# A fused block with selective scan and experts: some dBu products on VectorE, expert tiles every seven slots, list entries of 64 bytes, and a plan with longer slots

## The chip, the cores and the metric

The kernel runs on the eight cores of one Trainium2 chip. Each core takes two of the sixteen sequences, 4096 tokens, and computes them alone. The metric is the device time of the slowest core in microseconds. The profile is of one execution, on core 0 of it. Engines are called PE (TensorE), ACT (ScalarE), DVE (VectorE), POOL (GpSimd) and SP (SyncE).

## The reference, cut to what matters

```python
xn = layernorm(x)                                  # x: (16, 2048, 1024) float32
# attention branch: selective scan with 16 states for each of 1024 channels
u, v = split(xn @ in_proj_w.T + in_proj_b)
delta = softplus(u @ delta_proj_w.T)
Bmat = (u @ b_proj_w.T + b_proj_b).reshape(B, L, 8, 16)
u_conv = silu(causal_conv4(u) + conv_b)
dA  = exp(delta[..., None] * A)                    # A = -exp(a_log)
dBu = (delta * u_conv)[..., None] * repeat(Bmat, 128)
h_t = dA_t * h_{t-1} + dBu_t ;  y_t = sum_n h_t * c_param
attn = y * silu(v)
# feed-forward branch: shared part, and 2 of 8 experts for each token
shared = swiglu(xn @ w_shared_in) @ w_shared_out
probs = softmax(xn @ w_gate + gate_bias); top 2 of 8
hid = swiglu(xn @ w1_shared)                       # one hid for all experts
routed = sum_e wdense[:, e] * (hid @ w2[e])
out = x + attn + shared + routed
```

## The kernel before, in words

The 4096 tokens of a core are cut into 8 chunks of 512. States are laid out as 128 partitions (32 channels by 4 states) by 512 tokens, so a chunk has 128 scans, and the kernel 1024, numbered k. Scan k stands in slot k of an order written out by hand: every engine goes through the slots in a loop over `q` and issues in each slot its share of the scan work and then the items that a planner put there.

The scan work is a pipeline over three engines. ACT's `exp_of` (L884) writes dA of scan k into PSUM (`pA`, a ring of 3). POOL's `dbu_of` (L1356) multiplies `rep` (delta times u of 32 channels, each repeated four times) by `brep` (B, repeated) into `dbu`, a ring of 5 (`R_DB`). DVE's `scan_of` (L1062) makes `h` (a ring of 8). PE's `y_of` (L1510) sums every four scans with the output parameters into `pY`, and DVE's `z` (L1288) gates sixteen of them. POOL runs three slots ahead of the scan. The semaphore `s_dbu` counts POOL's products: scans, the reloads of `rep` and `brep` by SP's queue, and ACT's store of B wait for it.

The planner `build_plan` sorts the items that PE does by a wanted slot (`wanted_items`), gives each a length of `PE_US / SLOT_US` slots, and sets what follows on the other engines behind it. Its names are: `v`, `u`, `si`, `dl`, `cv`, `bp` for the products by weight columns, `ou` for the output product (shared part and z together), `hd` for the hidden layer of the experts, `gt` and `rk` for the gate and the rank of each token in its expert, `xe` and `em` for the transposes and the two half products of one expert tile. `st`/`s`/`m`, `vt`/`v` and `ct`/`cv`/`du` are what ACT, DVE and POOL do with their results.

The experts work on lists. For each chunk DVE's gate steps find two experts per token, and POOL scatters an entry (weight, token number) for each choice to its place in the list `lst` in HBM (`sc`, L1423). When all chunks are ranked, `ent` (L1444) gathers the list of 71 tiles of 128 entries, and `lt` (PE) and `tk` (DVE) turn it into indices. Then come the tiles e = 0 to 70: POOL gathers the hidden rows (`gth`, L1455) and the expert's weights where they change (`w2`, L1463), PE multiplies, ACT scales (L1025), and POOL adds the result to the output rows by a DMA that accumulates (`eadd`: one DMA of the whole tile, L1477, for e below `E_IN`; two halves, L1481, from `E_IN` on). Chunks 5 to 7 also add their shared output by accumulating DMAs (`add`, L1434). Adds to the same output half wait for one another's landing.

```python
    for e in range(NB):
        t = E0 + E_STEP * e
        if e >= E_IN:
            t = NSCAN + 3 + 3.4 * (e - E_IN)
```

So tile e is wanted in slot 688 + 8e, and tiles 41 to 70 behind the last scan.

Of the kernel before, what the change touches and what calls it, by code (L numbers as in the profile page):

```python
# [16 lines left out]
D = 1024  # L17
# [8 lines left out]
R_DB = 5  # L26
# [20 lines left out]
SLOT_US = 1.6  # L47
# [469 lines left out]
def pack_inputs(inp):  # L517
# [74 lines left out]
    lst = np.zeros((LROWS, 128, 2), f)  # L592
# [6 lines left out]
def build():  # L599
# [13 lines left out]
    lst0_h, zero_h = din("lst0", [LROWS, 128, 2]), din("zero", [128, D])  # L613
# [7 lines left out]
    lst_h = dint("lst", [LROWS * 128, 2], F32)  # L621
# [5 lines left out]
    s_scan s_exp s_dbu  # L627
# [6 lines left out]
    with ExitStack() as ctx:  # L634
# [55 lines left out]
        gw = T("gw", [128, 2, 2, 4, 2], F32)  # L690
# [14 lines left out]
        ent = xtok[:, 0, 640:896]  # L705
# [30 lines left out]
        with nc.Block("prog") as blk:  # L736
            @blk.sync
            def _(s):
# [12 lines left out]
                for slot, key in SP_L:  # L751
# [42 lines left out]
                    elif kind == "br":  # L794
                        n = key[1]
                        c, g = divmod(n, 8)
                        if n >= 2:
                            s.wait_ge(S.s_dbu, 16 * (n - 1))
# [59 lines left out]
            def _(sc):  # L858
# [38 lines left out]
                for q in range(Q0, Q1):  # L897
# [4 lines left out]
                    for key in ACT_AT.get(q, []):  # L902
# [88 lines left out]
                        elif kind == "bst":  # L991
                            c = key[1]
                            sc.wait_ge(S.ac_bp, c + 1)
                            if c > 1:
                                sc.wait_ge(S.s_dbu, 128 * (c - 1))
# [33 lines left out]
            def _(v):  # L1029
                def setup():  # L1030
# [15 lines left out]
                    v.memset(ones[:], 1.0).then_inc(S.dv_set, 1)  # L1046

# [3 lines left out]
                def scan_of(k):  # L1051
# [6 lines left out]
                    if c % 4 and k % 4 == 0:  # L1058
                        v.wait_ge(S.ac_stt, STT_POS[k // 4 - 32])
                    v.wait_ge(S.s_exp, k + 1)  # L1060
                    v.wait_ge(S.s_dbu, k + 1)
                    v.tensor_tensor_scan(h[:, k % R_H, :], pA[:, k % R_DA, :], dbu[:, k % R_DB, :],  # L1062
                                         0.0 if c % 4 == 0 else state[:, si:si + 1],
                                         ALU.mult, ALU.add).then_inc(S.s_scan, 1)

                def gate_step(c, s):
# [272 lines left out]
            def _(g):  # L1339
# [19 lines left out]
                for q in range(Q0, Q1):  # L1359
# [127 lines left out]
            def _(t):  # L1487
# [39 lines left out]
                for q in range(Q0, Q1):  # L1527
                    if q >= 4 and q % 4 == 0 and q // 4 <= NSCAN // 4:
                        y_of(q // 4 - 1)
                    for key in PE_AT.get(q, []):  # L1530
# [133 lines left out]
```

## Time and profile before

| what | us |
|---|---|
| median of 3 timed runs (lowest, highest) | 2330.68 (2328.76, 2340.15) |
| the profiled execution's own time | 2344.13 |
| its span, core 0 (all cores: 2300.2 to 2342.5) | 2342.5 |
| busy: PE, DVE, ACT, POOL | 1629.6, 1597.9, 1210.6, 1708.6 |
| first scan, last scan's end | 118.1, 2098.3 |
| scans of chunks 0 to 3 | 271.5, 251.7, 241.4, 230.1 |
| scans of chunks 4 to 7 | 266.7, 240.4, 242.3, 236.1 |
| from the last scan to the end | 244.2 |

A chunk's figure is the time from its first scan to the first scan of the next one. The scans are one chain from 118.1 to 2098.3 us, 1.93 us each on the mean, and the tail behind them is a stretch of its own. "Busy" is the union of recorded durations; the records of DVE and POOL overlap by some 0.1 us from one instruction to the next. "DVE h L1062 <- POOL dbu L1356" means that DVE sat idle before a scan until POOL's product was done.

### The profile page before, as it was taken

To read this page: it belongs to the slowest core of one execution; us is meant where nothing else is said; L and a number is where in the kernel's file an instruction comes from. 1 tells how busy PE (TensorE), PEld (TensorE's weight loads), DVE (VectorE), ACT (ScalarE), POOL (GpSimd) and SP (SyncE) were. 2 spreads that over 40 slices of the span, in tenths; PEclk is the share of its full clock that TensorE was granted. 3 is DMA by queue.
4 is the path that set the end of the run, shared out by engine and by line. 5 is a ranking of instruction groups with operands and counts; after the bars stand their busy time and mean duration, and the time that the engine had idled before them with its cause. 6 is when DMAs were issued, how large, how long until landed. Compare 5 with 4: busy or idle time off the path is not lost.

```text
span 2342.5 us, 36659 instructions; the slowest of 8 cores (2300.2 to 2342.5 us)
## 1 busy us (share of the span) xinstructions
PE 1629.6 (70%) x8273; PEld 710.8 (30%) x8410; DVE 1597.9 (68%) x1855; ACT 1210.6 (52%) x2008; POOL 1708.6 (73%) x1569
## 2 busy tenths in 40 slices
PE   4336387795788578877679746976787777656675
PEld 2112132332243223332234212422333333222232
DVE  2159379895999599979598877867786768560000
ACT  3245265553656375547356634765567656442332
POOL 3367467684877487768578666989888989885686
PEclk9758699897999789999799868998999889768898
DMA  7898995888697868674957556776876678636887
GB/s 183 81 145 181 96 190 161 184 135 142 165 232 157 117 170 262 175 132 137 181 172 119 149 97 156 207 149 150 196 205 154 147 173 239 143 76 96 169 122 135
DMA packets 183570, 367.69 MB, mean 157 GB/s; under 512 B 29518, under 2 KB 47054, under 8 KB 182176
## 3 DMA queue, kind: packets, MB, share of 16 engines
q1 hardware_dynamic: 118432, 238.77, 40.1%
q0 software_dynamic: 53024, 112.94, 30.8%
q10 hardware_dynamic: 11904, 13.63, 2.5%
q8 instruction: 77, 1.26, 0.2%
q14 instruction: 133, 1.09, 0.2%
HBM read 436.22 MB, written 116.99 MB: 236 GB/s over the span
## 4 chain that ended last, share of the span: by engine, by line
DMA 29%; issue 20%; DVE 15%; POOL 15%; PE 10%; ACT 4%; SPq 3%; another core or an unknown queue 2%; DVEq 1%; POOLq 1%; ACTq 0%
POOL dbu L1356 10%; DVE h L1062 10%; DMA out<-xtok,xf 9%; DMA ost<-x 5%; PE pG L1517 5%; DMA ring<-wsb 5%; DMA out<-ost 3%; DMA dud<-du 3%; DMA w1s<-w2b,xf 1%; ACT pA L884 1%; SPq L841 1%; PE pG L1608 1%; DMA wsb<-wst 1%; POOL du L1403 1%
## 5 line engine op out<-in xcount | busy, mean ns | idle before, releaser
L1356 POOL TENSOR_TENSOR dbu<-rep,brep 128x512 bf16<-128x512 bf16 x1024 | 1189.5, 1250 | 335.4 <-DVE h L1062 302.6
L884 ACT ACTIVATE pA<-rep,acol 128x512 f32<-128x512 bf16 x1024 | 705.0, 690 | 791.4 <-DVE h L1062 765.8
L1062 DVE TENSOR_TENSOR_SCAN h<-pA,state,dbu 128x512 bf16<-128x512 f32 x768 | 948.1, 1267 | 176.6 <-POOL dbu L1356 167.7
L1517 PE MATMUL pG<-xnT,ring 128*128 128x512 bf16 x1536 | 393.9, 407 | 120.2 <-DMA ring<-wsb 93.7
L1647 PE MATMUL pG<-w1s,xn 128*128 128x512 bf16 x1091 | 298.6, 425 | 123.3 <-DMA w1s<-w2b,xf 78.0
L1062 DVE TENSOR_TENSOR_SCAN h<-pA,dbu 128x512 bf16<-128x512 f32 x256 | 302.5, 1206 | 53.8 <-POOL dbu L1356 52.1
L1510 PE MATMUL pY<-h,csel 128*32 128x512 bf16 x1024 | 109.2, 415 | 211.4 <-DVE h L1062 210.0
L1517 PEld LDWEIGHTS pG<-xnT,ring 128*128 128x128 bf16 x1536 | 150.2, 103 | 323.0 <-issue 189.3
L1647 PEld LDWEIGHTS pG<-w1s,xn 128*128 128x128 bf16 x1136 | 114.7, 106 | 280.5 <-issue 191.5
L895 ACT ACTIVATE tt<-pG 128x512 f32<-128x512 f32 x256 | 148.1, 581 | 83.0 <-PE pG L1523 48.3
L1025 ACT ACTIVATE xtok<-pG,xf 128x512 f32<-128x512 f32 x142 | 96.2, 678 | 146.0 <-PE pG L1647 127.8
L1618 PE MATMUL pG<-ring,smid 128*128 128x512 bf16 x495 | 128.3, 402 | 34.0 <-DVE z L1288 15.6
L1584 PE MATMUL pG<-u,wdl 128*128 128x512 bf16 x496 | 123.4, 397 | 38.8 <-DVE ost L1316 24.3
L1608 PE MATMUL pG<-w1s,xf 128*128 128x512 bf16 x484 | 127.2, 406 | 33.3 <-DVE ost L1316 20.3
L1608 PE MATMUL pG<-w1s,xnT 128*128 128x512 bf16 x493 | 125.1, 397 | 14.6 <-DVE du L1272 4.7
L1481 POOL DMA_INDIRECT out<-xtok,xf x60 | 94.7, 1578 | 51.8 <-issue 23.6
L1517 PE MATMUL pG<-xnT,win 128*128 128x512 bf16 x512 | 121.7, 388 | 5.9 <-DVE s_t L1295 1.8
L1510 PEld LDWEIGHTS pY<-h,csel 128*32 128x32 bf16 x1024 | 29.0, 93 | 303.9 <-issue 300.4
L1316 DVE SCALAR_TENSOR_TENSOR ost<-pG,ost 128x512 f32<-128x512 f32 x40 | 26.8, 670 | 109.3 <-DMA ost<-x 106.5
L1403 POOL TENSOR_TENSOR du<-du,dlt 128x512 bf16<-128x512 bf16 x56 | 66.8, 1192 | 43.6 <-DVE du L1272 43.4
L1463 POOL DMA_INDIRECT w1s<-w2b,xf x71 | 74.5, 1049 | 17.2 <-issue 12.3
L1455 POOL DMA_INDIRECT hrow<-hid,xf x71 | 71.9, 1013 | 18.1 <-issue 13.9
(136 smaller groups left out, 1727.2 us busy)
## 6 DMA issues: line engine op xcount, KB each, us to landing
rep<-dud SPq DMA_DIRECT2D x256, 256.0 KB
ring<-wsb SPq DMA_DIRECT2D x256, 256.0 KB
brep<-bd SPq DMA_DIRECT2D x64, 512.0 KB
xtok<-x SPq DMA_DIRECT2D x32, 512.0 KB
w2b<-w POOLq DMA_DIRECT2D x32, 512.0 KB
ost<-x SPq DMA_DIRECT2D x40, 256.0 KB, 8.2
out<-ost SPq DMA_DIRECT2D x40, 256.0 KB, 5.4
dud<-du SPq DMA_DIRECT2D x64, 128.0 KB
```

The costliest lines, as they stand in the source:

```text
L884: sc.activation(pA[:, k % R_DA, :], rep[:, rr % R_REP, 0, :], AF.Exp, scale=acol[:, col:col + 1]).then_inc(S.s_exp, 1)
L895: sc.activation(tt[:, n % 2, :], bank(item), AF.Tanh, scale=0.5).then_inc(sem, 1)
L1025: sc.activation(eout[:, c % 2, TC * hh:TC * (hh + 1)], bank(key), AF.Copy, scale=wrow[:, c:c + 1]).then_inc(S.ac_em, 1)
L1062: v.tensor_tensor_scan(h[:, k % R_H, :], pA[:, k % R_DA, :], dbu[:, k % R_DB, :], 0.0 if c % 4 == 0 else state[:, si:si + 1], ALU.mult, AL ...
L1356: g.tensor_tensor(dbu[:, k % R_DB, :], rep[:, rr % R_REP, 1, :], brep[:, n % 2, ng, :], ALU.mult).then_inc(S.s_dbu, 1)
L1481: g.indirect_dma_start(out_h.rearrange("t (a f) -> (t a) f", a=2), off(toki[:, hh, c:c + 1]), eout[:, c % 2, TC * hh:TC * (hh + 1)], None, ...
L1510: ins = t.matmul(pY[32 * j:32 * j + 32, :], csel[:, (4 * gg + j) * 4 + ng, :], h[:, (4 * i + j) % R_H, :], start=(ng == 0), stop=(ng == 3) ...
L1517: ins = t.matmul(bank, lhs[:, 128 * kc:128 * (kc + 1)], xnT[:, c % 2, :, kc, :], start=(kc == 0), stop=(kc == 7))
L1584: ins = t.matmul(bank, wdl[:, g, kc, :], u[:, kc, 3:3 + TC], start=(kc == 0), stop=(kc == 7))
L1608: ins = t.matmul(bank, tile_of(4 * c + i)[:, kc, :], w1[:, 2 * hh + ab, kc, :], start=(kc == 0), stop=(kc == 7))
L1618: t.matmul(bank, smid[:, kc, 128 * i:128 * (i + 1)], ring[:, n % R_PC, TC * (kc % 2):TC * (kc % 2 + 1)], start=(kc == 0), stop=(kc == 7))
L1647: ins = t.matmul(bank, hidT[:, c % 2, 128 * kc:128 * (kc + 1)], w2s[:, c % 2, m0:m0 + TC], start=(kc == 0), stop=(kc == 7))
```

## The change: what it does

Four parts, of which the last two act through the planner.
- An entry of the list has 16 floats (`LENT`) instead of 2: entry, initial copy and gathered rows are eight times as long, and what is used stays in the first two. The entries `gw` have one buffer instead of two, so a chunk's gate step 14 waits for the scatters of the chunk before.
- From scan 640 on, in chunks 5 to 7, every sixth dBu is made by DVE, two slots ahead of its scan, and counted by a semaphore of its own (`s_dbv`). POOL leaves these out.
- Expert tiles are wanted every seven slots instead of eight, and 47 of them between the scans instead of 41.
- The planner takes a slot for 1.75 us instead of 1.6.

```diff
+LENT = 16
-E_STEP = 8
-E_IN = 41
+E_STEP = 7
+E_IN = 47
+V_EVERY = 6
+V_FIRST = 128 * 5
-SLOT_US = 1.6
+SLOT_US = 1.75
...
+def dbu_on_vector(k):
+    return k >= V_FIRST and k % V_EVERY == V_EVERY - 1
+
+
+DBV_N = [0]
+for _k in range(NSCAN):
+    DBV_N.append(DBV_N[-1] + dbu_on_vector(_k))
+
+
+def dbu_done(k):
+
+    waits = [("s_dbu", k - DBV_N[k])]
+    if DBV_N[k]:
+        waits.append(("s_dbv", DBV_N[k]))
+    return waits
...
-    lst = np.zeros((LROWS, 128, 2), f)
+    lst = np.zeros((LROWS, 128, LENT), f)
...
-        gw = T("gw", [128, 2, 2, 4, 2], F32)
+        gw = T("gw", [128, 2, 4, LENT], F32)
...
-        ent = xtok[:, 0, 640:896]
+        ent = xtok[:].rearrange("p a b -> p (a b)")
...
-                            s.wait_ge(S.s_dbu, kk + 1)
+                            for nm, val in dbu_done(kk + 1):
+                                s.wait_ge(SEM[nm], val)
...
-                    v.wait_ge(S.s_dbu, k + 1)
+                    if dbu_on_vector(k):
+                        v.wait_ge(S.s_dbv, DBV_N[k + 1])
+                    else:
+                        v.wait_ge(S.s_dbu, k + 1 - DBV_N[k])
...
+                def dbu_of(k):
+                    c, si = divmod(k, 128)
+                    gg, r = divmod(si, 16)
+                    ng, j = divmod(r, 4)
+                    rr = 32 * c + 4 * gg + j
+                    n = 8 * c + gg
+                    v.wait_ge(brs[n % 2], 16 * (n // 2 + 1))
+                    v.wait_ge(rps[rr % R_REP], 16 * (rr // R_REP + 1))
+                    v.wait_ge(S.s_scan, k - R_DB + 1)
+                    v.tensor_tensor(dbu[:, k % R_DB, :], rep[:, rr % R_REP, 1, :], brep[:, n % 2, ng, :],
+                                    ALU.mult).then_inc(S.s_dbv, 1)
...
-                        if c >= 2:
-                            v.wait_ge(scs[par], 128 * (c // 2))
-                        ins = v.reciprocal(gw[:, par, 0, :, 0], gs[:])
+                        if c >= 1:
+                            v.wait_ge(scs[1 - par], 128 * ((c + 1) // 2))
+                        ins = v.reciprocal(gw[:, 0, :, 0], gs[:])
...
                     if 0 <= q < NSCAN:
+                        if q + 2 < NSCAN and dbu_on_vector(q + 2):
+                            dbu_of(q + 2)
                         scan_of(q)
...
-                    if 0 <= q + 3 < NSCAN:
+                    if 0 <= q + 3 < NSCAN and not dbu_on_vector(q + 3):
                         dbu_of(q + 3)
```

DVE in the last quarter of chunk 7, before. L1062 is the scan, `v_s` and `z` are items of the plan.

```order
L1288 SCALAR_TENSOR_TENSOR z<-pY,v_s 128x512
L1062 SCALAR_TENSOR_TENSOR h<-pA,state,dbu 128x512
L1279 SCALAR_TENSOR_TENSOR v_s<-tt,pG 128x512
L1062 SCALAR_TENSOR_TENSOR h<-pA,state,dbu 128x512 x15
L1288 SCALAR_TENSOR_TENSOR z<-pY,v_s 128x512
L1062 SCALAR_TENSOR_TENSOR h<-pA,state,dbu 128x512 x2
```

DVE at the same place now; L1089 is the scan, L1102 the dBu.

```order
L1089 SCALAR_TENSOR_TENSOR h<-pA,state,dbu 128x512 x6
L1320 SCALAR_TENSOR_TENSOR v_s<-tt,pG 128x512
L1102 TENSOR_TENSOR dbu<-rep,brep 128x512
L1089 SCALAR_TENSOR_TENSOR h<-pA,state,dbu 128x512
L1329 SCALAR_TENSOR_TENSOR z<-pY,v_s 128x512
L1089 SCALAR_TENSOR_TENSOR h<-pA,state,dbu 128x512 x5
L1102 TENSOR_TENSOR dbu<-rep,brep 128x512
L1089 SCALAR_TENSOR_TENSOR h<-pA,state,dbu 128x512 x6
```

A dBu stands ahead of every sixth scan in DVE's own order.

POOL near the end of chunk 7, before: L1356 is the dBu, L1463 the weight gather, L1477 the expert add of a whole tile, L1455 the gather of hidden rows, L1434 the add of the shared output, L1481 the expert add of a half.

```order
L1356 TENSOR_TENSOR dbu<-rep,brep 128x512 x6
L1463 DMA w1s<-w2b,xf 128x8192
L1356 TENSOR_TENSOR dbu<-rep,brep 128x512 x2
L1477 DMA out<-xtok,xf 4224x1024
L1356 TENSOR_TENSOR dbu<-rep,brep 128x512 x2
L1455 DMA hrow<-hid,xf 128x512 x2
L1434 DMA out<-ost 128x512
L1455 DMA hrow<-hid,xf 128x512
L1434 DMA out<-ost 128x512
L1455 DMA hrow<-hid,xf 128x512
L1481 DMA out<-xtok,xf 8448x512
L1463 DMA w1s<-w2b,xf 128x8192
```

POOL at the same place now: L1397 is the dBu, L1505 the weight gather, L1519 the add of a whole tile, L1497 the gather of hidden rows, L1476 the add of the shared output.

```order
L1519 DMA out<-xtok,xf 4224x1024
L1397 TENSOR_TENSOR dbu<-rep,brep 128x512 x3
L1505 DMA w1s<-w2b,xf 128x8192
L1397 TENSOR_TENSOR dbu<-rep,brep 128x512
L1497 DMA hrow<-hid,xf 128x512
L1519 DMA out<-xtok,xf 4224x1024
L1497 DMA hrow<-hid,xf 128x512
L1505 DMA w1s<-w2b,xf 128x8192
L1519 DMA out<-xtok,xf 4224x1024
L1476 DMA out<-ost 128x512
L1497 DMA hrow<-hid,xf 128x512
L1476 DMA out<-ost 128x512
```

Where eight dBu stood between two expert adds there are now three or four, and two whole adds stand behind the last dBu, where none stood.

## Rows read from the trace of the kernel before

**Rows 1.** Busy time by stretch: chunks 5, 6, 7 and the tail.
```profile
core 0: us, PE busy (x) PEld busy (x) DVE busy (x) ACT busy (x) POOL busy (x), PEclk, DMA share, GB/s
...
1379.50:1619.90 240.40, 175.01 (x861) 76.59 (x875) 187.68 (x187) 140.40 (x245) 198.79 (x176) 0.88 0.64 152
1619.90:1862.20 242.30, 188.84 (x977) 83.50 (x993) 178.26 (x168) 152.58 (x265) 216.10 (x191) 0.94 0.72 176
1862.20:2098.30 236.10, 165.24 (x814) 72.61 (x826) 174.56 (x161) 129.85 (x198) 213.43 (x187) 0.83 0.69 163
2098.30:2342.50 244.20, 151.66 (x773) 71.14 (x788) 0.69 (x1) 72.36 (x94) 157.64 (x121) 0.85 0.75 128
```

**Rows 2.** What L1316 of DVE waited for, whole span: us, times.
```profile
  DMA ost<-x: 106.5, 9
```

**Rows 3.** Waits of chunk 5, then 6, then 7: us, times, longest.
```profile
DVE h L1062 <- POOL dbu L1356: 44.2, 26, 8.0
...
POOL xtok L1444 <- DMA lst<-gw,pidx: 10.7, 1, 10.7
...
DVE h L1062 <- POOL dbu L1356: 62.6, 39, 7.4
...
POOL out L1434 <- DMA out<-xtok,xf: 9.8, 3, 6.8
...
DVE h L1062 <- POOL dbu L1356: 61.4, 41, 6.6
```

**Rows 4.** Groups of POOL in chunk 6: count | busy us, mean ns | idle before.
```profile
L1356 POOL TENSOR_TENSOR dbu<-rep,brep 128x512 bf16<-128x512 bf16 x129 | 156.8, 1497 | 0.6
L1477 POOL DMA_INDIRECT out<-xtok,xf x15 | 24.4, 1624 | 9.1 <-DMA out<-xtok,xf 4.8 <-DVE h L1062 2.2 <-issue 2.0
L1455 POOL DMA_INDIRECT hrow<-hid,xf x16 | 16.1, 1005 | 3.0 <-issue 2.1 <-DVE h L1062 0.8 <-ACT xtok L1025 0.2
L1463 POOL DMA_INDIRECT w1s<-w2b,xf x15 | 15.7, 1046 | 3.0 <-issue 2.7 <-DVE h L1062 0.3
```

**Rows 5.** Timeline of POOL in chunk 5: start us, us, what.
```profile
1418.87 8.91 POOL L1356 TENSOR_TENSOR dbu<-rep,brep 128x512 bf16<-128x512 bf16 x8
```

**Rows 6.** Timeline of POOL in the tail.
```profile
2228.04 1.06 POOL L1463 DMA_INDIRECT w1s<-w2b,xf  x1 [0.31 <-DMA out<-xtok,xf]
2229.40 1.58 POOL L1481 DMA_INDIRECT out<-xtok,xf  x1 [0.30 <-issue]
2231.29 1.02 POOL L1455 DMA_INDIRECT hrow<-hid,xf  x1 [0.30 <-issue]
...
2234.50 1.06 POOL L1463 DMA_INDIRECT w1s<-w2b,xf  x1 [0.31 <-issue]
```

**Rows 7.** Groups of DVE before the first scan.
```profile
L1038 DVE TENSOR_TENSOR z<-z,brow 128x512 f32<-128x512 f32 x1 | 0.7, 694 | 0.1
...
L1035 DVE CAST brow<-z 128x512 bf16<-128x512 f32 x1 | 0.4, 419 | 0.0
```

**Rows 8.** Two lines of DVE: duration ns min/median/max, first and last start.
```profile
L1077 DVE TENSOR_TENSOR gd<-gl,gm x8: 160/164/2216, 55.0 to 1314.5; 128x32 f32<-128x32 f32 x8
...
L1138 DVE TENSOR_TENSOR gu<-gp,oh x8: 165/186/531, 68.2 to 1337.8; 128x32 f32<-128x32 f32 x8
```

**Rows 9.** Timeline of DVE, end of chunk 4 and start of chunk 5.
```profile
1358.82 3.83 DVE L1192 TENSOR_TENSOR xtok<-xtok 128x568 f32<-128x568 f32 x1
...
1382.63 2.87 DVE L1203 SCALAR_TENSOR_TENSOR xf<-xtok 128x69 uint32<-128x69 f32 x1
...
1389.17 2.38 DVE L1210 TENSOR_TENSOR xtok<-xtok 128x8 f32<-128x8 f32 x1
```

**Rows 10.** Timeline of POOL beside the last of them.
```profile
1389.26 2.27 POOL L1356 TENSOR_TENSOR dbu<-rep,brep 128x512 bf16<-128x512 bf16 x2
```

**Rows 11.** DMA before the first scan: packets, then an issue, KB, us to landing.
```profile
DMA packets 7370, 15.65 MB, mean 133 GB/s; under 512 B 1044, under 2 KB 3131, under 8 KB 7349
...
lst<-lst SPq DMA_DIRECT2D x1, 264.0 KB, 12.3
```

More of the change, by code:

```diff
@@ L612, in build @@
     kset_h, kper_h, ktab_h = din("kset", [128, NSET]), din("kper", [128, NPER]), din("ktab", [128, NTAB])
[L613 removed]
+    lst0_h, zero_h = din("lst0", [LROWS, 128, LENT]), din("zero", [128, D])
     out_h = nc.dram_tensor("out", [NTOK + 128, D], F32, kind="ExternalOutput").ap()
@@ L620, in build @@
     hid_h = dint("hid", [NTOK + 128, 512], F32)
-    lst_h = dint("lst", [LROWS * 128, 2], F32)
+    lst_h = dint("lst", [LROWS * 128, LENT], F32)
     sem_names = """
@@ L626, in build @@
     sc0 sc1 hs0 hs1 s_ent gt0 gt1 wl0 wl1 s_ad0 s_ad1
-    s_scan s_exp s_dbu
+    s_scan s_exp s_dbu s_dbv
     pe_y pe_xt pe_u pe_bp pe_gt pe_rk pe_dl pe_cv pe_v pe_si pe_hd pe_ou pe_lt pe_xe pe_em
@@ L797, in _ @@
                         if n >= 2:
-                            s.wait_ge(S.s_dbu, 16 * (n - 1))
+                            for nm, val in dbu_done(16 * (n - 1)):
+                                s.wait_ge(SEM[nm], val)
                         s.wait_ge(S.s_bst, 16 * (c + 1))
@@ L835, in _ @@
                             s.wait_ge(S.s_exp, kk + 1)
-                            s.wait_ge(S.s_dbu, kk + 1)
+                            for nm, val in dbu_done(kk + 1):
+                                s.wait_ge(SEM[nm], val)
                         if j == 0:
@@ L994, in _ @@
                             if c > 1:
-                                sc.wait_ge(S.s_dbu, 128 * (c - 1))
+                                for nm, val in dbu_done(128 * (c - 1)):
+                                    sc.wait_ge(SEM[nm], val)
                             sc.dma_start(bd_h[c % 2], b_sb[:]).then_inc(S.s_bst, 16)
@@ L1046, in setup @@
                     v.memset(ones[:], 1.0).then_inc(S.dv_set, 1)
+                    v.memset(gw[:], 0.0).then_inc(S.dv_set, 1)
                 def bank(key):
@@ L1120, in gate_step @@
                         v.wait_ge(S.dv_g, G_POS[(c, 13)])
-                        if c >= 2:
-                            v.wait_ge(scs[par], 128 * (c // 2))
-                        ins = v.reciprocal(gw[:, par, 0, :, 0], gs[:])
+                        if c >= 1:
+                            v.wait_ge(scs[1 - par], 128 * ((c + 1) // 2))
+                        ins = v.reciprocal(gw[:, 0, :, 0], gs[:])
                     elif s == 15:
                         v.wait_ge(S.dv_g, G_POS[(c, 14)])
-                        ins = v.tensor_tensor(gw[:, par, 1, :, 0], gx[:, 32:36], gw[:, par, 0, :, 0],
+                        ins = v.tensor_tensor(gw[:, 1, :, 0], gx[:, 32:36], gw[:, 0, :, 0],
                                               ALU.mult)
@@ L1129, in gate_step @@
                         tk = kper[:, P_TK + 4 * c:P_TK + 4 * c + 4]
-                        ins = v.tensor_copy(gw[:, par, :, :, 1],
+                        ins = v.tensor_copy(gw[:, :, :, 1],
                                             tk.unsqueeze(1).broadcast_to([128, 2, 4]))
@@ L1421, in _ @@
                             if c == 0:
+                                g.wait_ge(S.dv_set, 7)
                                 g.wait_ge(S.s_lst, 16)
                             g.indirect_dma_start(lst_h[:, :], off(pidx[:, c % 2, k, i:i + 1]),
-                                                 gw[:, c % 2, k, i, :], None).then_inc(scs[c % 2], 16)
+                                                 gw[:, k, i, :], None).then_inc(scs[c % 2], 16)
                         elif kind == "add":
@@ L1628, in _ @@
                             t.wait_ge(S.s_ent, 16)
-                            pairs = ent[0:NB, :].rearrange("b (p k) -> b k p", k=2)
+                            pairs = ent[0:NB, :].rearrange("b (p k) -> b k p", k=LENT)
                             t.transpose(bank[:, 0:NB], pairs[:, 0, :], idf[0:NB, 0:NB])
```

## The prediction, on record before the changed kernel ran

> **What bounds the kernel now.** I read the stretches first, then what DVE waits for in the last chunks, then POOL's groups, then the tail. The cut at the chunk borders [rows 1] shows three regimes. In chunk 5 (1379.5 to 1619.9 us), chunk 6 (to 1862.2) and chunk 7 (to 2098.3) POOL is the busiest engine: 198.8 of 240.4, 216.1 of 242.3, 213.4 of 236.1 us, with DVE at 187.7, 178.3 and 174.6. After the last scan comes a tail of 244.2 us, in which DVE does nothing and 30 expert tiles are finished. Chunks 0 to 4 are another regime, where DVE waits for `ost<-x` loads (106.5 us in nine waits, [rows 2]); the change touches them only by the plan.
>
> The reader is to see in the waits [rows 3] that in chunks 5 to 7 a scan's idle time is ended by the POOL's dBu: 44.2, 62.6 and 61.4 us. So the scans run there at POOL's pace, and POOL's own waits (10.7 us for the last list scatter in chunk 5, 9.8 us in chunk 6 for an expert add to land before a shared-output add) are passed on to DVE. What POOL does in chunk 6 is in [rows 4]: 129 dBu, and 15 or 16 of each of three indirect DMAs per expert tile (1.62, 1.00 and 1.05 us). A dBu costs POOL 8.91 / 8 = 1.11 us, start to start [rows 5]; its recorded durations overlap.
>
> In the tail POOL paces too. From one weight gather to the next it is 2234.50 - 2228.04 = 6.46 us [rows 6]: 1.06 + 1.58 + 1.02 + 1.58 us of issuing and four gaps of 0.30.
>
> **The sum, made against the profiled execution (2344.1 us; the median of the timed runs, 2330.7, is 13.4 lower, and I carry the difference over to it).**
>
> *dBu moved.* 64 of the last 384 dBu go to DVE, 21.3 a chunk. POOL loses 21.3 x 1.11 = 23.7 us a chunk. DVE gains them. No 128x512 product of 16-bit operands stands in DVE's rows; the nearest are the f32 product at 0.69 us and the cast into bf16 at 0.42 [rows 7]. I take 0.4, the nearer in bytes; 0.69 would add 6 us a chunk. The lower end is the 0.16 of a 32-element product [rows 8].
>
> *A lock between the two engines.* A DVE product with both inputs in SBUF takes 0.16 us, but it took 2.22 us once at the same size [rows 8], 2.38 for 8 elements and 2.87 for 69 [rows 9], each time when POOL worked without a pause: two dBu from 1389.26 [rows 10] cover the 8-element case to its end. Eleven such instructions of this core met a busy POOL, from 0.53 us [rows 8] to 3.83 for 568 elements [rows 9]; less their own time they waited 1.5 us on average. The other cases, where DVE sets the pace and POOL has just stopped, show none of it. The moved dBu is such an instruction, and behind it stand its scan and all of DVE; ACT's exponentials and PE's y wait for that scan. So a moved dBu is put at 0.4 + 1.5 = 1.9 us of DVE, 21.3 x 1.9 = 40 us a chunk, and at 0.3 us of POOL (6 us a chunk), which is held while DVE multiplies.
>
> The Trainium skill, "SBUF — State Buffer", section "Who interferes with whom", says that a DVE instruction with two SBUF inputs contends with a GpSimd instruction that reads SBUF, and the one that came second is blocked for the other's whole length; the trace agrees (2.38 us for 8 elements). By the Trainium skill, "VectorE: DVE Perf Modes", section "The perf-mode tier table", an all-bf16 tensor_tensor in SBUF runs at twice the f32 rate, which speaks for the lower of the two rows; with the table "(58 + FD/2)/0.96" of its errata section my estimate is 0.33 us, and the sum would fall by 1.5 us a chunk.
>
> *More tiles between the scans.* One tile costs POOL 1.62 + 1.00 + 1.05 = 3.7 us [rows 4]. The plan puts one more add in chunk 5, one in chunk 6 and three in chunk 7, moves two du products (1.1 us each) out of each of chunks 5 and 6 and three into chunk 7.
> - Chunk 5: POOL 198.8 - 23.7 + 3.7 - 2.2 = 176.6, and its 41.6 us of idle and 6 for the lock give 224. DVE 187.7 + 40 = 228. DVE is later: 228, so -12.
> - Chunk 6: POOL 216.1 - 23.7 + 3.7 - 2.2 = 193.9, its idle 26.2 and 6 give 226; DVE 178.3 + 40 = 218 and 3 of other waits. 226, so -16.
> - Chunk 7: POOL 213.4 - 23.7 + 11.1 + 3.3 = 204.1, idle 22.7 and 6 give 233; DVE 215. 233, so -3. In this chunk the planner is up to 21 slots behind and sends expert adds three to five slots apart; each must wait for the one before it to land.
>
> PE was busy 151.7 us in the tail for 30 tiles, so at most 5.1 us a tile [rows 1]: 165.2 + 15.3 = 180.5 of 233 in chunk 7 and 194 of 226 in chunk 6, beside the other engines.
>
> *Tail.* 24 tiles instead of 30: 6 x 6.46 = -38.8. But two whole adds now stand behind the last dBu, where none stood, and each waits for the one before: one wait of up to 6.8 us as in [rows 3] and its issue of 1.6 gives +8. So -31.
>
> *List entries of 64 bytes.* The first copy of the list grows from 264 KB to eight times that, 1848 KB more; at the mean of 133 GB/s before the first scan [rows 11] it is 13.9 us of transfers, in the queue ahead of loads of chunk 1 alone. The first products run meanwhile and I take 0; the upper end is 13.9. The scatters keep their 1.0 us of POOL. If the last of them lands sooner, up to the 10.7 us in chunk 5 [rows 3] can go; I take 0. The wait of the one `gw` buffer is for scatters issued 30 slots and more before: 0. SP's waits for both counters: 0, since DVE makes dBu k two slots ahead of scan k, at most one slot later than POOL did.
>
> *Longer slots in the plan.* PE items of chunks 1 to 5 move up by 1 to 5 slots, those of chunks 6 and 7 down by up to 15. I take 0 for it, and 15 us to either side, a seventh of the 106.5 us of [rows 2].
>
> Sum: -12 - 16 - 3 - 31 = -62 us, so 2282 for the profiled execution and 2269 for the median.
>
> **Rivals.**
> - *No lock worth speaking of.* When POOL is relieved it is the one that waits, DVE mostly finds it idle, and a moved dBu costs 0.4. Then chunk 5 is 176.6 + 41.6 = 218, chunk 6 is 220, chunk 7 is 227, the tail loses its full 38.8: -22 - 22 - 9 - 39 = -92, 2239. For it speaks that most of the eight executions of the products in [rows 8] took 0.16; against it, that POOL stays near 85% busy.
> - *Only the tail.* The scans don't get faster since each us that POOL saves comes back as a wait of DVE or of the crowded adds: -31, 2300. For it speaks that chunk 7 has 40 instead of 32 expert halves on PE and -3 in my own sum.
> - *The lock decides, slower.* A moved dBu in the order of DVE waits until POOL has filled its ring of five, as the 568-element case (3.83 us). Then DVE needs 540.5 + 64 x 3.83 + 11 of other waits = 797 in the three chunks, which took 718.8: +78, less 31 of the tail: +47, 2378. It decides from (718.8 + 31 - 540.5 - 11) / 64 = 3.1 us for each moved dBu; the average of the eleven is below that.
> - *The plan costs what the tail gives.* If the `ost<-x` waits of chunks 0 to 4 grow by half, +53, the sum is -9, 2322: no difference. Nothing in the rows points to it but their size.
>
> **How the numbers follow.** Chances: forecast 0.50 (own range 2245 to 2292), no lock 0.22, only the tail 0.16, slower by the lock 0.05, plan 0.07. The range of 8 in 10 takes the cases on both sides, less the copy's and the plan's ends beyond: 2228 to 2306. A measurement tells about 0.5% (12 us) from no change. Faster by more than that: the first three, less a hundredth, 0.87; within it 0.07; slower 0.06.
>
> **What would show it.** In the profile after: 47 whole expert adds and 48 halves, a tail of about 213 us with 6.46 us a tile; chunks 5, 6 and 7 at 228, 226 and 233 us; POOL's dBu fewer by 64 and its busy time near 177, 194 and 204; DVE's own dBu with a shortest time near 0.4 and a mean near 1.9 us, next to a dBu of POOL when long. It is wrong if DVE's dBu shows 0.4 throughout (the first rival), if scans in chunk 7 still wait 60 us for POOL's dBu (the second), if its mean is over 3 us (the third), or if scan 640 starts over 15 us away from 1379.5.

## The result, and the profile after

The changed kernel takes 2162.5 us (median of four runs, 2159.6 to 2164.6); the kernel before, in the runs beside it, 2329.7 (2324.1 to 2340.2). The ratio is 0.928 with a 95% interval of 0.924 to 0.931. Forecast were 2269 us and at best 2228: the sign was right, and the size missed by 106 us. In some executions the cores 0 to 3, or 4 to 7, show a lower granted clock and take some per cent longer: the ratios below are of undisturbed executions alone, the medians and ranges of all.

The head of the page after, span and busy time of each engine:

```profile
span 2162.7 us, 36854 instructions; the slowest of 8 cores (2132.2 to 2162.7 us)
## 1 busy us (share of the span) xinstructions
PE 1614.0 (75%) x8272; PEld 707.7 (33%) x8410; DVE 1672.0 (77%) x1920; ACT 1209.4 (56%) x2008; POOL 1629.4 (75%) x1499
```

Busy time by stretch of core 0 after: start, chunks 0 to 7, tail; columns as in [rows 1].

```profile
0.00:95.10 95.10, 48.00 (x257) 22.02 (x261) 27.71 (x64) 40.08 (x58) 40.24 (x44) 0.95 0.77 189
95.10:333.00 237.90, 153.01 (x758) 62.89 (x764) 189.56 (x224) 130.35 (x229) 183.86 (x187) 0.82 0.87 174
333.00:553.90 220.90, 180.21 (x917) 77.87 (x934) 206.04 (x245) 133.60 (x235) 175.14 (x170) 0.94 0.73 178
553.90:781.50 227.60, 184.47 (x954) 79.73 (x970) 208.16 (x253) 138.81 (x240) 175.16 (x172) 0.92 0.71 182
781.50:1002.00 220.50, 186.15 (x1001) 82.20 (x1016) 213.76 (x283) 136.88 (x211) 173.20 (x168) 0.93 0.58 185
1002.00:1228.60 226.60, 182.45 (x966) 79.04 (x981) 215.47 (x284) 136.74 (x239) 177.33 (x164) 0.91 0.54 175
1228.60:1469.50 240.90, 178.94 (x866) 76.99 (x878) 210.29 (x201) 139.74 (x245) 175.31 (x155) 0.86 0.60 162
1469.50:1708.50 239.00, 191.54 (x1006) 86.49 (x1021) 202.65 (x188) 154.00 (x267) 197.45 (x172) 0.92 0.74 182
1708.50:1948.70 240.20, 179.76 (x920) 80.22 (x938) 197.68 (x186) 139.47 (x214) 201.44 (x175) 0.88 0.72 168
1948.70:2162.70 214.00, 129.47 (x640) 60.20 (x650) 0.71 (x2) 59.77 (x78) 130.31 (x100) 0.83 0.73 128
```

Set against the page before, core 0 in both:

| stretch | before | after | difference | forecast |
|---|---|---|---|---|
| start | 118.1 | 95.1 | -23 | 0 |
| chunks 0 to 4 | 1261.4 | 1133.5 | -128 | 0 |
| chunks 5 to 7 | 718.8 | 720.1 | +1 | -31 |
| tail | 244.2 | 214.0 | -30 | -31 |
| span | 2342.5 | 2162.7 | -180 | -62 |

The start and chunks 0 to 4 give 151 of the 180 us. The forecast had put 0 there and spent nearly all its working on chunks 5 to 7, which did not move. The largest wait of DVE in chunks 0 to 4 disappears. These rows of after answer to [rows 2]; both are waits of the line that adds x to a shared output (L1316 before, L1357 now):

```profile
  PE pG L1665: 18.9, 5
  DMA ost<-x: 2.7, 2
```

106.5 us of waiting for loads of x became 2.7. The loads are the same, on the same queue. What changed about them is seen in the 45 us that follow the first of the seventh group of eight list scatters. Before (1242 to 1287 us), all packets and then queue 1, which carries the loads of `ring`, `ost` and `rep` (packets, MB, share of 16 engines):

```profile
DMA packets 2526, 4.51 MB, mean 100 GB/s; under 512 B 501, under 2 KB 683, under 8 KB 2520
...
q1 hardware_dynamic: 1931, 3.88, 67.4%
```

After, from the same scatter on (1108 to 1153 us):

```profile
DMA packets 3717, 6.65 MB, mean 148 GB/s; under 512 B 511, under 2 KB 895, under 8 KB 3710
...
q1 hardware_dynamic: 3022, 5.86, 41.3%
```

Queue 1's packets are of the same size, 2.0 KB on the mean. They occupied an engine for 0.674 x 16 x 45 / 1931 = 0.251 us each before and for 0.413 x 720 / 3022 = 0.098 us now. So in these 45 us a packet occupied its engine 2.6 times as long. On the other cores it is the same: from the first scatter of this group on, 0.20 to 0.38 us over the eight cores before, 0.10 on each now.

The start is shortened in the same way. Before the first scan, POOL's `du` waits until SP's queue has stored an earlier one; this row of before has none that answers to it in after:

```profile
POOL du L1403 <- DMA dud<-du: 23.1, 4, 8.8
```

Over the eight cores this wait is 16 to 26 us before, and absent on all of them now, which is the size of what the start gained.

### The profile page after: what moved, and what is told of

Its sections match the earlier page's. It is cut to its first block, busy times and chain, and to the rows that moved or that the text cites. A ratio compares the mean times of both kernels' runs of the same rounds, so it can differ in the third digit from the quotient of the medians.

```text
span 2162.7 us, 36854 instructions; the slowest of 8 cores (2132.2 to 2162.7 us)
## 1 busy us (share of the span) xinstructions
PE 1614.0 (75%) x8272; PEld 707.7 (33%) x8410; DVE 1672.0 (77%) x1920; ACT 1209.4 (56%) x2008; POOL 1629.4 (75%) x1499
## 3 DMA queue, kind: packets, MB, share of 16 engines
q0 software_dynamic: 53008, 113.91, 30.5%
## 4 chain that ended last, share of the span: by engine, by line
PE 23%; DMA 22%; issue 20%; DVE 18%; POOL 11%; ACT 4%; DVEq 1%; SPq 1%; POOLq 0%; ACTq 0%
DVE h L1089 11%; DMA out<-xtok,xf 8%; PE pG L1559 7%; POOL dbu L1397 7%; DMA ring<-wsb 5%; PE pG L1650 3%; PE pG L1689 3%; DMA out<-ost 3%; PE pG L1660 3%; DMA wsb<-wst 2%; DMA xtok<-x 2%; ACT pA L906 1%; PE pG L1626 1%; DMA w1s<-w2b,xf 1%; PE pG L1665 1%
## 5 line engine op out<-in xcount | busy, mean ns | idle before, releaser
L1397 POOL TENSOR_TENSOR dbu<-rep,brep 128x512 bf16<-128x512 bf16 x960 | 1118.9, 1217 | 251.6 <-DVE h L1089 234.0
L1089 DVE TENSOR_TENSOR_SCAN h<-pA,state,dbu 128x512 bf16<-128x512 f32 x768 | 946.0, 1265 | 82.3 <-POOL dbu L1397 77.5
L1089 DVE TENSOR_TENSOR_SCAN h<-pA,dbu 128x512 bf16<-128x512 f32 x256 | 302.4, 1207 | 29.8 <-POOL dbu L1397 28.6
L1048 ACT ACTIVATE xtok<-pG,xf 128x512 f32<-128x512 f32 x142 | 96.4, 679 | 137.1 <-PE pG L1689 120.0
L1626 PE MATMUL pG<-u,wdl 128*128 128x512 bf16 x497 | 116.1, 382 | 8.4 <-DVE v_s L1320 4.2
L1523 POOL DMA_INDIRECT out<-xtok,xf x48 | 75.6, 1575 | 44.2 <-DMA out<-xtok,xf 18.2
L1519 POOL DMA_INDIRECT out<-xtok,xf x47 | 76.2, 1621 | 41.6 <-DMA out<-ost 16.7
L1505 POOL DMA_INDIRECT w1s<-w2b,xf x71 | 74.2, 1045 | 26.1 <-issue 11.4
L1102 DVE TENSOR_TENSOR dbu<-rep,brep 128x512 bf16<-128x512 bf16 x64 | 87.2, 1363 | 0.0
```

The lines of the kernel that those rows point to most:

```text
L1048: sc.activation(eout[:, c % 2, TC * hh:TC * (hh + 1)], bank(key), AF.Copy, scale=wrow[:, c:c + 1]).then_inc(S.ac_em, 1)
L1102: v.tensor_tensor(dbu[:, k % R_DB, :], rep[:, rr % R_REP, 1, :], brep[:, n % 2, ng, :], ALU.mult).then_inc(S.s_dbv, 1)
L1397: g.tensor_tensor(dbu[:, k % R_DB, :], rep[:, rr % R_REP, 1, :], brep[:, n % 2, ng, :], ALU.mult).then_inc(S.s_dbu, 1)
L1626: ins = t.matmul(bank, wdl[:, g, kc, :], u[:, kc, 3:3 + TC], start=(kc == 0), stop=(kc == 7))
```

## The experiments

Each ratio is to the kernel before on the same chip. Two figures for stages are used below: a chunk's time as the median over the eight cores of the profiled execution (for chunks 0 to 4 the sum of the five medians), and queue 1's time per packet in the 45 us from that scatter on, worked out as above.

| kernel | start | chunks 0 to 4 | 5 | 6 | 7 | tail |
|---|---|---|---|---|---|---|
| before | 117.2 | 1255.0 | 236.8 | 236.8 | 236.1 | 244.6 |
| after | 95.6 | 1128.9 | 238.7 | 235.9 | 240.4 | 214.6 |
| after_again (the same kernel) | 96.4 | 1114.8 | 238.4 | 234.6 | 237.8 | 215.4 |
| l16_only | 94.7 | 1113.7 | 237.7 | 235.7 | 233.9 | 244.8 |
| plan_only | 117.3 | 1205.0 | 233.5 | 236.9 | 231.8 | 244.5 |
| all_but_l16 | 116.4 | 1232.5 | 234.6 | 236.6 | 240.6 | 211.7 |
| pitch64_write8 | 96.1 | 1120.0 | 238.8 | 234.5 | 240.2 | 210.2 |
| lent8 | 96.3 | 1129.7 | 229.8 | 236.9 | 241.8 | 213.1 |
| lent4 | 103.9 | 1168.1 | 224.3 | 234.8 | 240.4 | 210.6 |
| expert_stride | 99.5 | 1141.9 | 223.7 | 237.3 | 241.5 | 212.2 |
| stride_1k | 98.7 | 1127.5 | 223.9 | 235.7 | 240.4 | 209.9 |
| eight_slots | 95.5 | 1131.2 | 234.1 | 231.1 | 227.8 | 245.1 |
| mix_slot | 94.9 | 1119.1 | 223.9 | 235.8 | 240.7 | 213.8 |
| mix_slot2 (the same kernel) | 94.3 | 1108.7 | 224.3 | 233.5 | 240.1 | 211.5 |
| combo | 94.3 | 1121.9 | 222.1 | 234.9 | 240.8 | 210.5 |

The two rows of the changed kernel show how far one execution can be trusted: 14 us in chunks 0 to 4, 3 in a later chunk. The profiled executions of all_but_l16 and lent4 were 13 and 11 us above their medians, those of plan_only and stride_1k 20 and 24 below, so that their rows may be off by as much.

### Which part of the change

The theory (A below) was that the list entries of 64 bytes give what the start and chunks 0 to 4 gained; the rivals, that the longer slots do, or the parts together.

**l16_only**: the kernel before with the entries, their copy and the single `gw` buffer of the change, and nothing else of it.

```diff
+LENT = 16
-        gw = T("gw", [128, 2, 2, 4, 2], F32)
+        gw = T("gw", [128, 2, 4, LENT], F32)
```

> The kernel before with the 64-byte list entries alone (one gw buffer included). The changed kernel started its scans 23 us earlier and ran chunks 0 to 4 in 1133 us instead of 1261, which neither the moved dBu nor the tiles can do, since they act from chunk 5 on. Theory A: scatters of 8 bytes hold the DMA queues, and the entries of 64 bytes free them. Then this kernel is near 2330 - 150 = 2180 us, its first scan starts near 95 us, and the waits of DVE for the ost loads, 106.5 us before, fall under 10. Theory B: the plan with longer slots did it. Then this kernel is at 2330 to 2345 us and the waits stay at some 100 us.

Measured: 2174.5 us against 2317.4, ratio 0.940 (0.932 to 0.948). The start is 22 us shorter and chunks 0 to 4 are 141 us shorter; everything from chunk 5 on stays. Queue 1's packets take 0.097 us. The waits for `ost` are 15.3 us, not quite the "under 10" that was expected. This part alone gives most of what the whole change gives.

**plan_only**: the kernel before with the longer slots.

```diff
-SLOT_US = 1.6
+SLOT_US = 1.75
```

> The kernel before with SLOT_US = 1.75 alone. Theory A (entries): 2310 to 2340 us, with the waits for the ost loads still near 100 us and the first scan near 118 us. Theory B (plan): 2180 to 2220 us. The first scan cannot move by the plan, as the items ahead of it stand in the same order, so theory B has to leave 23 us to the entries in any case.

Measured: 2300.7 us, ratio 0.988 (0.978 to 0.998), a gain of 28 us by the ratio, between 5 and 50. Both expectations missed it: it lies below the 2310 to 2340 of theory A, and far above those of theory B. The start stays at 117.3 us, and a packet of queue 1 takes 0.849 x 720 / 2008 = 0.304 us on the profiled core, 0.14 to 0.30 over the eight. The loads are still slow, if less so on some cores; whether the gain comes from these or from work that is placed so that less of it waits is not separated.

**all_but_l16**: the changed kernel with entries of 8 bytes.

```diff
-LENT = 16
+LENT = 2
```

> The changed kernel with entries of 8 bytes again, all else as changed. Theory A: it loses what the entries gave, 150 to 170 us, and comes to 2310 to 2330; first scan near 118 us. Theory B: it stays near 2190. If parts interact, this number and that of the entries alone do not add up to the whole 167 us.

Measured: 2284.5 us, ratio 0.980 (0.970 to 0.989). All the rest of the change gives 2%, which is about what had been forecast for all of it. That is more than theory A left to it, 2310 to 2330 us. This kernel has the single `gw` buffer too, so the buffer is not what made l16_only fast. The old wait is back at its old size:

```profile
  DMA ost<-x: 97.6, 10
```

And so is the slow queue (1245 to 1290 us): 0.824 x 720 / 2582 = 0.230 us a packet.

```profile
q1 hardware_dynamic: 2582, 5.00, 82.4%
```

POOL's wait at the start, for `du` to be stored, is back as well, 19 to 23 us over the eight cores.

**no_dve_dbu**: the changed kernel with every dBu on POOL.

```diff
-V_FIRST = 128 * 5
+V_FIRST = 128 * 8
```

> The changed kernel with all dBu on POOL; tiles, plan and entries as changed. POOL's busy time in chunks 5 to 7 was 175, 197 and 201 us of 241, 239 and 240; with 21.3 products of 1.11 us put back it is 199, 221 and 225. If the moved dBu are worth what the prediction gave them, chunks 6 and 7 go to about 250 us each and the kernel to 2185 to 2200. If DVE's waits in the lock eat the gain, it stays within 8 us of 2162.

Measured: 2205.0 us, without a ratio, so that the time itself settles nothing. On the cores 4 to 7, the undisturbed ones of its profile, chunks 5 to 7 take 726.7 us, against 714.8 and 715.6 in the two executions of the changed kernel. The dBu on VectorE are worth 12 us in the three chunks: 10 in chunk 7 (250.7 against 241.0 and 239.8) and 6 in chunk 6 (241.3 against 235.4 and 234.5), while chunk 5 is 3 to 4 us longer with them (235.0 against 238.2 and 239.2). Chunk 7 came near the 250 us that were expected, chunk 6 did not.

### What about the small entries is slow

**pitch64_write8**: the entries stay 64 bytes apart, and a scatter writes only the first 8 of them.

```diff
-                                                 gw[:, k, i, :], None).then_inc(scs[c % 2], 16)
+                                                 gw[:, k, i, 0:2], None).then_inc(scs[c % 2], 16)
```

> The changed kernel, entries still 64 bytes apart in the list, but each scatter writes the 8 used bytes of an entry alone. Theory A1, the size of a write: it falls back by most of what the entries gave, to 2260 to 2310 us, first scan near 117 us. Theory A2, neighbours: writes of 8 bytes were slow since up to eight entries of the list share 64 bytes and are written at nearly the same time; then it stays at 2160 to 2180 us.

Measured: 2173.2 us against 2340.6, ratio 0.927 (0.922 to 0.933). So it is not the size of a write. Queue 1 in the same stretch (1104 to 1149 us):

```profile
q1 hardware_dynamic: 3024, 5.86, 41.3%
```

That is 0.098 us a packet, the figure of the changed kernel, with writes of 8 bytes. What matters is where the writes land, not how many bytes each has.

**lent8** and **lent4**: entries 32 and 16 bytes apart.

```diff
-LENT = 16
+LENT = 8
```

```diff
-LENT = 16
+LENT = 4
```

> The changed kernel with entries of 32 bytes. If 64 bytes is the size from which a write to HBM is cheap, this one is as slow as the kernel with 8-byte entries, 2270 to 2310 us, with the first scan near 117 us. If any size over some tens of bytes does, it is at 2155 to 2175. A value between them would mean that the cost falls with the size.

> The changed kernel with entries of 16 bytes, four of them in 64 bytes. Entries of 8 bytes 64 bytes apart and entries of 32 bytes were both free, so what counts is how dense the entries lie. If several entries within 64 bytes are the trouble (eight before, two with 32-byte entries), four should cost something between: 2180 to 2260 us. If only the bytes of one entry in some larger block count, or only the densest case, it is at 2145 to 2175.

Measured: 32 bytes apart 2157.4 us, ratio 0.919 (0.913 to 0.926); 16 bytes apart 2199.2 us, ratio 0.932 (0.924 to 0.940). 32 bytes are enough. At 16 part of the loss is back: chunk 0 takes 261.2 us instead of 233, and the loads of x are waited for 25.4 us instead of 2.7. POOL's wait for the store of `du` at the start is 7 to 9 us over the eight cores, between the 16 to 26 of before and none.

**expert_stride** and **stride_1k**: the changed kernel with entries 8 bytes apart again, as before, but with more room between the lists of two experts. The lists began 4096 entries, 32,768 bytes, apart; here they begin 41,984 and 33,792 bytes apart.

```diff
-LENT = 16
+LENT = 2
+ESTR = NTOK + 9 * 128
-    kp[:, P_RUN:P_RUN + 8] = NTOK * np.arange(8, dtype=f)[None, :]
+    kp[:, P_RUN:P_RUN + 8] = ESTR * np.arange(8, dtype=f)[None, :]
```

```diff
+ESTR = NTOK + 1 * 128
```

> The changed kernel with entries of 8 bytes, but with 41,984 bytes from the start of one expert's list to the next one's in place of 32,768. If eight lists a power of two apart fall on the same part of the memory and this is what slows the writes, it comes down to 2155 to 2190 us. If it is the entries that lie side by side within one expert's list, it stays where the kernel with 8-byte entries was, at some 0.98 of the kernel before.

> The changed kernel with entries of 8 bytes and 33,792 bytes from one expert's list to the next (1 KB more than before, where 9 KB more gave a ratio of 0.939 to the kernel before and 0 gave 0.980). If it is enough that the lists are no power of two apart, the ratio is 0.93 to 0.95 and chunk 0 takes about 244 us. If parts of the memory are dealt out in blocks larger than 1 KB, so that the eight lists still lie near one another, it is 0.955 to 0.98 with chunk 0 at 255 to 272 us.

Measured: ratios 0.939 (0.930 to 0.948) and 0.945 (0.928 to 0.962), against 0.980 for the same kernel with lists 32,768 bytes apart. One kilobyte more between the lists gives most of the gain at 8 bytes an entry, and by the intervals 9 KB more give no more. Queue 1 in stride_1k (1116 to 1161 us):

```profile
q1 hardware_dynamic: 3002, 5.82, 53.5%
```

0.535 x 720 / 3002 = 0.128 us a packet (0.11 to 0.14 over the eight cores): half of the 0.251 of before, and still above the 0.098 of entries 64 bytes apart. POOL's wait for the store of `du` is 2 to 5 us. So both matter, the closeness within a list and the distance of the eight lists.

The Trainium skill, "DMA: Bandwidth & Descriptors", section "Latency and other measured facts", tells of large copies that run at half rate when their rows lie 4 MiB apart, and at full rate when the distance is padded by 4 KiB; its row calls the mechanism, channels of HBM that several streams hit at once, an inference. The runs here are alike in kind, at much smaller distances: lists 32 KB apart are slow and 33 KB apart mostly not. Whether the reason is the same, no run here shows. But at 64 bytes an entry the lists lie 262,144 bytes apart, a power of two as well, and that is the fastest layout for queue 1; so distance alone does not explain it. Which part of the memory the close writes share, and why the loads of other addresses wait for it, stays open.

### Chunks 5 to 7

**v_psum**: DVE's dBu takes its second operand from PSUM (dA of an earlier scan) in place of `brep`, so that one operand is in SBUF. The values of `h` in these scans are not the reference's.

```diff
-                    v.tensor_tensor(dbu[:, k % R_DB, :], rep[:, rr % R_REP, 1, :], brep[:, n % 2, ng, :],
+                    v.wait_ge(S.s_exp, k - 1)
+                    v.tensor_tensor(dbu[:, k % R_DB, :], rep[:, rr % R_REP, 1, :], pA[:, (k - 2) % R_DA, :],
```

> The changed kernel, but the 64 products on DVE read dA from PSUM in place of B from SBUF, so their values, and what the scans of the last three chunks make of them, are not the reference's. The instruction itself gets longer (0.66 us is what DVE takes with one PSUM input), but has one SBUF input. If a second SBUF input is what made it wait for POOL (median 0.83, mean 1.36, longest 6.27 us in the changed kernel), all 64 take 0.65 to 0.70 us, DVE saves some 45 us of 87, and chunks 5 to 7 go from 720 us to 690 to 710. If the waits come from anything else between the engines, the longest stays over 2 us.

Measured: 2161.2 us, ratio 0.917 (0.912 to 0.922). DVE's 64 dBu in the changed kernel and then in this one (ns shortest/median/longest, first and last start):

```profile
L1102 DVE TENSOR_TENSOR dbu<-rep,brep x64: 391/834/6273, 1225.1 to 1938.3; 128x512 bf16<-128x512 bf16 x64
```

```profile
L1103 DVE TENSOR_TENSOR dbu<-rep,pA x64: 654/661/682, 1264.2 to 1954.2; 128x512 bf16<-128x512 bf16 x64
```

With one operand in PSUM none of the 64 takes over 0.69 us. With both in SBUF the shortest takes 0.39 and the longest 6.27. The eight cores of the changed kernel agree: means of 1.36 to 1.46 us and longest ones of 5.1 to 6.3. The longest on core 0, on DVE, and POOL beside it:

```profile
1449.19 6.27 DVE L1102 TENSOR_TENSOR dbu<-rep,brep 128x512 bf16<-128x512 bf16 x1
```

```profile
1448.49 2.27 POOL L1397 TENSOR_TENSOR dbu<-rep,brep 128x512 bf16<-128x512 bf16 x2
1450.71 1.15 POOL L1444 TENSOR_TENSOR du<-du,dlt 128x512 bf16<-128x512 bf16 x1
1451.82 1.14 POOL L1397 TENSOR_TENSOR dbu<-rep,brep 128x512 bf16<-128x512 bf16 x1
1452.93 1.14 POOL L1444 TENSOR_TENSOR du<-du,dlt 128x512 bf16<-128x512 bf16 x1
1454.04 1.14 POOL L1397 TENSOR_TENSOR dbu<-rep,brep 128x512 bf16<-128x512 bf16 x1
1455.33 1.01 POOL L1505 DMA_INDIRECT w1s<-w2b,xf  x1 [0.16 <-issue]
```

DVE's product ends at 1455.46, just when POOL's row of six products without a gap is over. On the cores 4 to 7 chunks 5 to 7 take 697.8 us against the same 714.8 and 715.6. So the path is 17 us shorter without the lock, although each product takes 0.27 us more by itself.

**eight_slots**: the changed kernel with the expert tiles as before.

```diff
-E_STEP = 7
-E_IN = 47
+E_STEP = 8
+E_IN = 41
```

> The changed kernel with tiles every eight slots, 41 between the scans. The tail goes back from 214 to 245 us. If the six tiles cost POOL and the crowded adds what the tail gives, the three chunks come down by 15 to 30 us and the kernel stays at 2155 to 2175 us; if the tiles between the scans are free, it is at 2185 to 2195.

Measured: 2178.3 us, ratio 0.930 (0.926 to 0.935). The tail is 30.5 us longer and chunks 5 to 7 are 22 us shorter (693.0 against 715.0; against after_again 18). Six tiles thus cost 3.0 to 3.7 us each between the scans and 5.1 behind them. Their move is worth some 10 us in the profiles, and by the ratios no difference can be told. The median lies between the two expectations; the 22 us bear out the first, that the six tiles have their price between the scans too.

### What the changed kernel leaves, and a faster one

Entries of 64 bytes have a price in chunk 5, where the whole list is gathered once: 238.7 us with 64 bytes, 229.8 with 32, 224 with 16, and with 8 where the lists are moved apart. (In all_but_l16, with 8 bytes and slow loads, it is 234.6.) In pitch64_write8, which writes 8 bytes and gathers 64, it is 238.8, so it is not the writes; the gather is what is left. In after (KB where shown, us from issue to landing), with the first copy of the list ahead of it:

```profile
lst<-lst SPq DMA_DIRECT2D x1, 2112.0 KB, 23.7
...
xtok<-lst,ridx POOLq DMA_INDIRECT x1, 34.7
```

Before it landed after 9.7 us. While it runs, a load of weight columns stands still and PE with it:

```profile
1273.86 6.48 PE L1559 MATMUL pG<-xnT,ring 128*128 128x512 bf16 x16 [17.86 <-DMA ring<-wsb]
```

This stop of PE is 16.7 to 18.6 us over the eight cores, and 7.0 to 8.7 in lent8, where the gather lands after 21 to 23. DVE then waits for ACT's step behind these products, and POOL's dBu wait for the scans, 18.0 us in one piece (waits of chunk 5, after: us, times, longest):

```profile
PE pG L1559 <- DMA ring<-wsb: 17.9, 1, 17.9
...
DVE s_t L1336 <- ACT tt L917: 16.1, 1, 16.1
...
POOL dbu L1397 <- DVE h L1089: 43.7, 28, 18.0
```

**mix_slot**: entries of 32 bytes, and the planner takes a slot for 1.6 us up to scan 640 and for 1.75 from there on. (The denser expert tiles need the longer slots: with 1.6 throughout the planner finds no place for the gate product `z` in time.) **combo** is the same with DVE's dBu only from chunk 6 on.

```diff
-LENT = 16
+LENT = 8
-        cost = PE_US[kind] / SLOT_US
+        cost = PE_US[kind] / (SLOT_US if t >= 640 else 1.6)
```

```diff
-V_FIRST = 128 * 5
+V_FIRST = 128 * 6
```

> Entries of 32 bytes, and the planner takes a slot for 1.6 us up to slot 640 and for 1.75 behind it. With the entries of 64 bytes alone, under the plan of 1.6, chunks 0 to 4 took a median over the cores of 1114 us, in the changed kernel 1129. If the plan with longer slots costs these 15 us, this one is at 2135 to 2150 us; if the 15 us are noise between runs, it stays at 2150 to 2160.

> As the kernel with the mixed slot, and DVE makes dBu in chunks 6 and 7 alone. In chunk 5 POOL was busy for 175 of 241 us and waited 44 us for scans, so the 21 products there can only load DVE, with 29 us of its time. If that is so, chunk 5 loses 3 to 10 us and this kernel is the fastest, at 2130 to 2145 us.

Measured: mix_slot 2139.7 us (2137.4 to 2140.8), ratio 0.915 (0.907 to 0.922); combo 2147.3 us, ratio 0.918 (0.909 to 0.928), the same within the intervals. It was expected to be the fastest and is not; its chunk 5 is 2 us shorter than mix_slot's, where 3 to 10 were expected. Chunk 4 goes from 225.5 to 217.4 us, as in l16_only, which also has slots of 1.6: once the loads are fast, the longer slots cost some 7 us there (223.9 in after_again and 224.7 in lent8, 218.0 in mix_slot2). These are chunks 4 and 5 of mix_slot, core 0; PE's wait for `ring` in chunk 5 is 7.7 us in five pieces.

```profile
1002.60:1219.20 216.60, 189.25 (x979) 80.77 (x994) 206.93 (x280) 137.44 (x240) 173.90 (x162) 0.91 0.60 187
1219.20:1440.40 221.20, 172.50 (x857) 76.19 (x869) 213.25 (x207) 138.80 (x244) 178.72 (x157) 0.90 0.64 170
```

**after_again** and **mix_slot2**: the changed kernel and mix_slot, both unaltered, on one chip.

> The changed kernel as it is, as the measure for the next: 2155 to 2165 us.

> The kernel with 32-byte entries and slots of 1.6 us in the plan up to slot 640, again, on the same chip as the changed kernel. If the longer slots cost 12 to 20 us in chunks 0 to 4 and the smaller entries spare a few more in chunk 5, it is 0.985 to 0.992 of the changed kernel, 2130 to 2145 us, with chunk 4 at 218 instead of 226 us.

Measured: after_again 2156.5 us (2153.8 to 2211.7), ratio 0.936 (0.925 to 0.948); mix_slot2 2146.5 us (2129.5 to 2173.6), without a ratio. Of the undisturbed executions, the two of mix_slot2 took 2129.5 and 2130.4 us and the four of after_again 2153.8 to 2168.6: they do not overlap, but two are too few for an interval. The profiles have the same sign: in them chunks 4 and 5 take 218.0 + 224.3 = 442.3 us, against 223.9 + 238.4 = 462.3 in after_again. That mix_slot beats the kernel before is shown; that it beats the changed one, by 10 us or more, is likely and not settled.

## Why the prediction was wrong, by its steps

**List entries of 64 bytes: the step that failed.** It was taken as 0, with +13.9 for the copy and -10.7 for one scatter's landing as its ends. Measured alone it is a ratio of 0.940, some 140 us. The price of the copy was seen rightly as hidden (23.7 us in the queue, and the start is shorter, not longer). What the step lacked is the other direction: it asked what a scatter costs POOL and when it lands, and not what it does to the transfers beside it. It also left out the gather of the longer rows, which costs chunk 5 some 9 to 14 us by lent8 and lent4. The 106.5 us of [rows 2] were read as the habit of chunks 0 to 4 and used only to size the plan. A look at when these waits fall would have cost little. One of them, in the timeline of DVE before, begins at 1283.2, while queue 1's packets take 0.251 us behind the scatters of 1242 to 1270:

```profile
1297.88 0.69 DVE L1316 SCALAR_TENSOR_TENSOR ost<-pG,ost 128x512 f32<-128x512 f32 x1 [14.69 <-DMA ost<-x]
```

The bounds of the term were bounds on its known effects; the range could not hold an effect that no rival named.

**Longer slots: perhaps past the bound.** Forecast 0 with 15 us to either side. Alone it gave 28 us by its ratio, while the loads were slow, but the interval of 5 to 50 reaches inside the bound; with fast loads it costs 6 to 8 us in chunk 4. Of the rival that the plan spoils the tail's gain nothing is seen.

**The tail: right.** -30 against -31, 214.0 us against 213, and 47 whole adds and 48 halves, as forecast. A tile without waits takes 6.45 us there, and of the two whole adds one waited, for 3.9 us where up to 6.8 had been put.

**Chunks 5 to 7: -31 forecast, +1 measured.** POOL's busy time came out as worked out: 175.3, 197.5, 201.4 us against 177, 194, 204. The six tiles did too, 3.0 to 3.7 us each against 3.7 by [rows 4]. The lock was there, with a smaller size: the 64 dBu took 87.2 us in all, so 1.36 on the mean, 0.39 of their own and 0.97 of waiting, where 0.4 and 1.5 had been forecast. The step that failed for these chunks is the one that carried POOL's idle time over as it was, 41.6, 26.2 and 22.7 us. It grew to 65.6, 41.5 and 38.8. DVE is one sequence, so its account closes: 540.5 busy + 168.2 waiting for POOL's dBu [rows 3] + 10.1 of others = 718.8 before; now 610.7 + 76.9 + 32.5 = 720.1. The 91 us that DVE no longer waits for POOL went into 70 us more of its own work (87 of dBu, less 17 of items that now fall elsewhere) and 22 us of other waits, of which the one behind the list gather has 16.1. The waits of the three chunks that are left (us, times, longest):

```profile
DVE h L1089 <- POOL dbu L1397: 9.4, 6, 4.0
...
DVE h L1089 <- POOL dbu L1397: 26.1, 12, 6.8
...
POOL out L1519 <- DMA out<-ost: 15.5, 2, 8.4
...
DVE h L1089 <- POOL dbu L1397: 41.4, 18, 8.0
...
POOL out L1476 <- DMA out<-xtok,xf: 14.7, 3, 6.0
```

In chunks 6 and 7 about half of POOL's idle time, 20.2 and 15.9 us, is spent waiting for an add to land, against 14.6 and 12.9 before; what the rest of the growth comes from no run separates. The second rival, only the tail, had the outcome right for these chunks: they got no faster. The sign that it had named did not appear, though: it was 60 us of waiting for POOL's dBu in chunk 7, and 41.4 are left of 61.4. Of the prediction's own signs of being wrong one did appear: scan 640 starts at 1228.6 us, 151 from 1379.5.

**The lock as the slower rival.** It would have needed 3.1 us a product; 1.36 were measured. Its opposite, no lock, is ruled out by the row of 6.27 us and by v_psum.

## What to carry to other kernels

A wait for a transfer in one stage is not background until it is known what else runs on the DMA engines at that moment: divide a queue's share by its packets in the stretch and compare it with a quiet one. Where small scattered writes run beside loads, try a wider spacing first, since it costs a constant: here 32 bytes from entry to entry were enough, and with 8 bytes one kilobyte more between the lists gave most of it. When work moves from the engine that is waited for to the one that waits, close the account of the waiting engine (its work plus its waits), and do not carry the other's idle time over.

## What the hardware showed that was not expected

- Eight scatters of 128 entries of 8 bytes, 3.5 to 5 us apart, made the 2-KB packets of another queue take 0.251 us instead of 0.098 in these 45 us. In before, 600 packets of at most 4 KB took over 2 us each up to 20 us behind the last scatter, in all_but_l16 433, in lent4 71, and in after 5.
- Writes of 8 bytes are harmless at 64 bytes apart (0.098 us a packet), and 8-byte entries in lists moved by 1 KB are nearly so (0.128).
- A gather of 71 rows from HBM lands after 9.7 us with rows of 1 KB, after 24.0 (mix_slot) with rows of 4 KB and after 34.7 with rows of 8 KB, and at 8 KB PE waited 18 us for a load of another queue meanwhile.
- DVE's product of two bf16 operands in SBUF, 128x512, takes 0.39 us by itself, with one of them in PSUM 0.65; beside POOL's products without a gap it waited up to 5.9 us.
